# Six matmuls over zeros at the start of TensorE's program in place of three

### Which function is being tuned?

```python
def _cin(x, weights, biases):
    B, F, D = x.shape
    hidden = x
    finals = []
    n_layers = len(weights)
    for i, (w, b) in enumerate(zip(weights, biases)):
        size = w.shape[0]
        z = jnp.einsum('bhd,bfd->bhfd', hidden, x).reshape(B, hidden.shape[1] * F, D)
        y = jnp.einsum('bcd,oc->bod', z, w) + b[None, :, None]
        y = jax.nn.relu(y)
        if i != n_layers - 1:
            hidden, direct = (y[:, :size // 2, :], y[:, size // 2:, :])
        else:
            direct = y
        finals.append(direct)
    return jnp.concatenate(finals, axis=1).sum(-1)
```

### Which lines change?

One constant is changed, the number of matmuls over zeros ahead of TensorE's first step.

```diff
-WARM = 3
+WARM = 6
```

### What did one profiled run look like?

The page is one execution under the profiler, slowest core; times in us unless marked ns, Lnnn a source line. Parts: engine busy times, 40 slices in busy tenths (PEclk is TensorE's granted clock), DMA queues, the critical chain, the costliest instruction groups (busy, mean ns, idle before and its releaser), DMA issues.

```text
span 267.6 us, 3359 instructions; the slowest of 8 cores (262.7 to 267.6 us)
## 1 busy us (share of the span) xinstructions
PE 250.1 (93%) x902; PEld 170.2 (64%) x902; DVE 232.3 (87%) x225; ACT 228.3 (85%) x492; POOL 226.4 (85%) x106
## 2 busy tenths in 40 slices
PE   6397996999999989999999999999999999998994
PEld 2143553776767757686767757676767767785672
DVE  3679997899779979999979989988998989899771
ACT  2368958979988898999989998989999898997971
POOL 1526796997997989899999899898889899997990
PEclk9689997999999999999999999999999999999999
DMA  6967997774936376583839375583829275201000
GB/s 139 304 210 187 307 265 264 177 273 124 286 80 227 142 176 236 141 277 100 290 119 255 142 200 208 150 292 91 300 70 270 78 175 206 71 0 43 6 0 10
DMA packets 18084, 46.13 MB, mean 172 GB/s; under 512 B 3184, under 2 KB 3408, under 8 KB 18064
## 3 DMA queue, kind: packets, MB, share of 16 engines
q1 hardware_dynamic: 18064, 45.90, 57.3%
HBM read 38.85 MB, written 0.10 MB: 146 GB/s over the span
## 4 chain that ended last, share of the span: by engine, by line
PE 44%; ACT 26%; issue 12%; DVE 9%; DMA 6%; SPq 1%; POOL 1%; ACTq 1%; DVEq 0%
PE y L432 20%; PE y L422 12%; ACT zh L490 12%; PE y L443 11%; DVE z L707 6%; ACT top L542 4%; ACT direct L522 4%; DMA sq_parts<-sq_high 3%; ACT hidden L513 3%; DMA raw_w1b<-w1b 3%; ACT hidden_ps L509 2%; DVE zl L285 1%; DVE z_ps L707 1%; ACT row_ps L558 1%; PE y L459 1%
## 5 line engine op out<-in xcount | busy, mean ns | idle before, releaser
L285 POOL TENSOR_TENSOR zl<-z,zh 128x1024 fp32r<-128x1024 f32 x89 | 210.9, 2410 | 19.8 <-ACT zh L490 19.7
L490 ACT ACTIVATE zh<-z 128x1024 fp32r<-128x1024 f32 x89 | 94.7, 1070 | 8.8 <-DVE z L707 8.2
L432 PE MATMUL y<-zh,w2h 128*128 128x512 f32 x184 | 83.0, 451 | 5.0 <-ACT zh L490 5.0
L432 PE MATMUL y<-zh,w2l 128*128 128x512 f32 x184 | 72.1, 392 | 0.0
L422 PE MATMUL y<-z,raw_w 128*128 128x512 f32 x144 | 69.3, 604 | 0.0
L707 DVE TENSOR_TENSOR z<-swapped_ps,x_rot 128x1024 f32<-128x1024 f32 x57 | 67.2, 1215 | 2.2 <-PE y L422 1.7
L707 DVE TENSOR_TENSOR z<-hidden_ps,x_rot 128x1024 f32<-128x1024 f32 x53 | 62.8, 1215 | 0.0
L443 PE MATMUL y<-zl,w2h 128*128 128x512 f32 x184 | 55.5, 399 | 0.4 <-DVE zl L285 0.4
L285 DVE TENSOR_TENSOR zl<-z_ps,zh 128x1024 fp32r<-128x1024 f32 x31 | 37.8, 1219 | 14.3 <-ACT zh L490 14.0
L432 PEld LDWEIGHTS y<-zh,w2h 128*128 128x128 f32 x184 | 34.7, 189 | 24.1 <-issue 10.3
L432 PEld LDWEIGHTS y<-zh,w2l 128*128 128x128 f32 x184 | 34.6, 188 | 11.9 <-issue 5.7
(11 more groups left out here) (39 smaller groups left out, 172.1 us busy)
## 6 DMA issues: line engine op xcount, KB each, us to landing
x_rot<-x_rots SPq DMA_DIRECT2D x60, 512.0 KB, 6.7
x_row<-x_rows SPq DMA_DIRECT2D x16, 256.0 KB, 7.7
swapped<-hidden SPq DMA_DIRECT2D x32, 64.0 KB, 2.0
swapped<-hidden SPq DMA_DIRECT2D x16, 128.0 KB, 2.4
sq_parts<-sq_high SPq DMA_DIRECT2D x28, 64.0 KB, 3.6
raw_w<-w SPq DMA_DIRECT2D x4, 256.0 KB, 9.3
sq_parts<-sq_low SPq DMA_DIRECT2D x14, 64.0 KB, 3.9
x_sq<-x_own SPq DMA_DIRECT2D x3, 256.0 KB, 5.3
```

The source lines that it names most:

```text
L285: eng.tensor_tensor(zl[:, slot(step), :], from_z, zh[:, slot(step), :].bitcast(F32), ALU.subtract).then_inc(s_low[step.kind], 1)
L432: mm = pe.matmul(y, w[:, step.k * PAIR + j, :], zh[:, slot(step), j * C:(j + 1) * C], start=step.first() and j == 0 and w is wh, stop=Fals ...
L490: act.activation(zh[:, slot(step), :], from_z, ACT.Copy).then_inc(s_high, 1)
```

### How long did it take before?

| what | before |
|---|---|
| time, median of 3 runs | 269.89 us (269.54 to 270.98) |
| the profiled execution's own time | 269.42 us |
| its span on the slowest core (core 6) | 267.6 us |
| spans of the eight cores | 262.7 to 267.6 us |
| mean granted TensorE clock of the cores | 0.981 (core 6) to 0.993 |
| busy share PE, DVE, ACT, POOL | 93%, 87%, 85%, 85% |
| the chain of waits, share by engine | PE 44%, ACT 26%, issue 12%, DVE 9%, DMA 6% |

### Faster or slower?

The kernel now needs 0.7% less time.

| what | before | after |
|---|---|---|
| time, median of 12 runs | 269.65 us (268.44 to 282.24) | 267.74 us (265.96 to 269.49) |
| ratio to before | 1 | 0.993, 95% interval 0.9906 to 0.9954 |
| spans of the eight cores, profiled execution | 262.7 to 267.6 us | 262.2 to 265.1 us |
| mean of the eight spans | 264.99 us | 263.29 us |
| mean granted clock of the cores | 0.981 to 0.993 | 0.994 to 1.000 |

The account below looks back on a forecast made before the run. In the first 20 us no engine is full: the kernel waits for weights, then for TensorE's first sums. Moving everything behind up by about 1.4 to 1.9 us, 269.9 - 1.7 gives 268.2 us, range 266.6 to 270.0 us.

Parts of the forecast that it names:

- The clock falls in the idle gap, and more zeros keep it up: TensorE before the folded weights: idle 4.86 us lowers the clock; first eight records take 5.87 us, at full clock 3.60.
- Six more records cost 2.7 us, end near 8.7 us and push nothing back: TensorE's start: six added records at 0.45 us each end before the folded weights at 10.82 us.
- The clock is still up after a gap of 2.1 us, narrowly: TensorE at 10.82 us: the clock fell about 2.4 us after the zeros ended, so the first sums save 2.3 us.
- VectorE caps its gain at 1.4 us, ScalarE's chain gains up to 1.9 us: Behind the first sums: ScalarE waits 2.34 us for them, VectorE 1.38 us for ScalarE's results; VectorE's earlier products cap its gain.
- Everything behind moves up, and nothing later has a fixed time that would eat it: After the first sums: everything, queued loads included, moves up by about 1.4 to 1.9 us.
- The dip to 0.79 at 40 to 48 us may spread and cost 1.7 us: Slower rival: full DMA queues stall TensorE, one more low-clock stretch gives 271.6 us; slower by over 0.5%: chance 0.09.
- the forecast 1.4 to 1.9: Everything behind the first sums was to move up by about 1.4 to 1.9 us.

### Why was the prediction right, and which of its steps missed?

The prediction was 268.2 us, faster by 1.7 us, and 267.74 us was measured, faster by 1.9 us. **The main cause of the measured gain is that the first layer 1 sums are ready about 2.2 us earlier, as TensorE's clock no longer falls while it waits for the folded weights.** Over the cores the matmul behind those sums starts at 13.17 us in place of 15.33 on average; the weights themselves came only 0.12 us earlier. VectorE, which works on the sums next, passes 1.36 us of it on. That the sums' time is what counts was shown from both sides: with six zeros and the clock kept, but the sums pushed back to the old time by three more zeros, the ratio to before was 1.0028 (0.9988 to 1.0067), so the gain was gone; with the clock low as before, but one of the four first matmuls left out, the sums came 0.93 us earlier and the ratio was 0.997 (0.9942 to 0.9998).

- *The clock falls in the idle gap, and more zeros keep it up.* Right. The first eight records took 5.18 to 6.50 us on the eight cores before and 3.70 on all eight after; the granted clock of core 6 at 12 to 14 us went from 0.50 to 1.00. The Trainium skill's page "TensorE: Matmul & The Clock Gate", section "Part 1: The HAM clock gate (the "warmup" mystery)", says that "the default state is throttled, and activity releases the throttle". The trace agrees by the pace of the records, though the row of the granted clock reads 1.00 there: the first zero records, which nothing preceded, start 0.85 to 1.02 us apart and the last ones 0.43.
- *Six more records cost 2.7 us, end near 8.7 us and push nothing back.* Nearly. They cost 3.07 us and ended at 9.03 us on core 6 (7.72 us for twelve), as the clock there rose later than before, near 6 us; the gap was 1.45 us, not 2.1. On one core the zeros were the last thing before the first real matmul, with no idle time shown, at 9.75 us; the weights were there at 9.70.
- *The clock is still up after a gap of 2.1 us, narrowly.* The doubt was justified, but gap length alone is no measure. With four zeros the clock was kept on three cores of eight, one of them over a gap of 3.29 us, and lost over 2.18 us on another; in one execution with six zeros a core lost it over 1.87 us.
- *VectorE caps its gain at 1.4 us, ScalarE's chain gains up to 1.9 us.* Right for VectorE: on core 6 its first layer 2 product came 1.79 us earlier, less the 0.33 us by which the weights were early there: 1.46. Over the eight cores it came 1.36 us earlier. ScalarE's first rounding of layer 2, line L490, moved on core 6 from 20.48 to 17.98 us: 2.50, or 2.17 with the same correction, which is more than the 1.9; the prediction shows no working for that term. The chain of waits moved from TensorE to VectorE at this place.
- *Everything behind moves up, and nothing later has a fixed time that would eat it.* Half right, and the step that missed. Near 40 us TensorE's matmul over the squares of chunk 2 (the 40 us point) waits for a transfer of these squares, and the prediction's sum has no term for it. Its time is not fixed: it was issued 1.36 us earlier on average, and TensorE's wait for it averaged 0.68 us in place of 0.94, so on average it ate nothing of the gain. Of the 2.16 us at the first sums 0.8 us were lost at VectorE, which has no idle time left, and the shorter wait gave a part back: 1.66 us at the 40 us point. But the wait is uneven, 0 to 2.12 us before and 0 to 1.71 after, and in the profiled executions it picks the slowest core: on one core the first sums came 1.49 us earlier and this point stayed at 38.66 us. Taking that wait away from the kernel with three zeros made it faster by 0.6% by itself (ratio 0.9942, 0.9912 to 0.9973), and made the way from the first sums to this point the same 23.8 us on all cores. A second load that the sum left out held ScalarE on two cores after the change: it came only at 13.88 and 14.00 us, and the work on the first sums began at 14.94 and 15.06, though VectorE was not idle there either.
- *The dip to 0.79 at 40 to 48 us may spread and cost 1.7 us.* It did not spread in the profiled executions: it was on two cores before and on one after, and the way from the 40 us point to the end was 0.5 to 0.8 us longer on them (225.3 and 225.4 against 224.5 to 224.8), less than the 1.7 us that the rival was priced at. Over the twelve executions after the change the slowest core's mean granted clock was 0.987 to 0.994 in eleven, so some fall of the clock is still on the core that sets the time; where it lies is read for one execution only.

That 1.9 us came so close to 1.7 is partly luck. Over all executions with their cores on record the average core gained 1.2 to 1.3 us (263.67 us after, 264.84 and 264.98 before), just below the forecast 1.4 to 1.9. The rest belongs to the slowest core: on the latest core of the profiled executions the point at 40 us moved from 42.24 to 39.80 us, 2.44 us, where the average is 1.66.

What stays open: how much the whole gain would be without the wait for the squares, and whether three zeros placed later give the same time. In both kernels many cores (20 of 48 and 28 of 40) ran at a low granted clock, 0.81 from 15 to 20 us on in their traces; the core spans without it (28 and 12) average 263.3 us in each, close to the 263.67 after the change. That points at a like gain on the average core and shows nothing of the slowest one.

### What carries over to other kernels?

Look for the last idle stretch of TensorE before its first real work, and whether the first records behind it run at half the pace of the next ones: that difference is what warming can give, and it counts only as far as something waits for just those results: here the next engine, VectorE, had 1.1 us of idle time to lose and passed on 1.36 of 2.16 us. Place the warming work by when it ends, not by its number, and look at all cores, since the core that loses the clock sets the time. Then follow the earlier start to the next engine that has no idle time left, and to the waits for transfers behind it: these can differ from core to core, and the longest one picks the slowest core.

### What was not expected of the hardware?

- The first zero records run at half pace while the row of the granted clock reads 1.00: in the first 4.65 us before the change, the first records start 0.85 to 1.02 us apart and the window 0 to 8 us shows no lower clock. At the start, the pace of equal records tells more than that row.
- Cores of one execution, with the same program, differ in when the clock rises: the twelve zero records took between 6.90 us (core 4) and 8.46 us (core 5).
- The clock can fall after the real work has begun. With six zeros and the wait for squares taken out, the one core that lost it started its first real records at 10.01, 10.54 and 10.97 us, at full pace, and the next four 0.81 to 0.86 us apart.
- The path behind a late start is very regular: 23.79 to 23.85 us from the first sums to the third chunk's on eight cores, with three zeros and the wait for the transfer of squares taken out.
